# Two matmuls of 256 columns in place of each one of 512, in the query-key and output products of a transformer layer

## The chip, the core and the metric

The kernel runs on one core of one Trainium2 chip. The metric is device time in microseconds, from runs of the whole program. The profile of one execution gives the times inside it. The core has TensorE (matmuls, "PE", and its weight loads, "PEld"), VectorE ("DVE"), ScalarE ("ACT"), GpSimd ("POOL") and SyncE ("SP", which issues the transfers).

## What is computed

The token stage makes 1024 values for each of 64 rows and 32 channels from complex powers. A class token goes ahead of the 64 rows, so there are 65 rows of 1024 for each channel. Then come attention over the features of each token, and a linear layer with its low-rank updates, both behind a layer norm and with a residual:

```python
h = tok_ref(A_abslog, A_phase, x, 1024)                 # 32 x 64 x 1024
h = concatenate([broadcast(cls_tok), h], axis=1)        # 32 x 65 x 1024
q, k, v = (einsum('bse,edh->bsdh', layernorm(h), W) + b for W, b in ...)
scores = einsum('bsde..', q, repeat(k)) / sqrt(32)      # per token, 32 x 32
h = h + (softmax(scores) @ repeat(v)).reshape(..., 1024)
n = layernorm(h)
h = h + n @ W.T + bias + sum_e w_e * (n @ A_e.T) @ B_e.T
```

## The kernel before

**Work and tiles.** The 65 rows are cut into 17 groups of 128 tokens (four rows of 32 channels; group 0 is the class token). Weights are made once at the start: means are taken out of them, and each weight matrix is split into a high part of type fp32r and the low rest (`wh`, `wl` for the queries, keys and values, `fh`, `fl` for the output, whose low-rank updates are merged into it). Each group's activations, turned so that features lie on partitions, are split in the same way into `hh` and `hl`.

**The products.** `passes` (L795 on) lists the matmuls of one product. For each of eight feature chunks it takes `hh` against the high and the low weights, and then, for each chunk, `hl` against the high weights: 24 matmuls, all accumulated into one tile in PSUM. The activation chunk (128 x 128) is the stationary operand and the weight rows are the moving one. L802 is the line that issues each of them. The query-key product has 512 columns into `Q[:, 0:512]`, the value product 256 columns into `Q[:, 512:768]`, and the output product two halves of 512 columns into `F`. So a group has 24 + 24 + 48 matmuls of this kind. 512 columns of fp32 fill one bank of PSUM.

**The order.** Every engine has a program of its own, written out by hand, with semaphores between them. `start` does groups 0 and 1 in part. Then `step(i)` is run for i from 1 to 17. It holds the output product of group i-1, the scores and attention of group i, and the token stage and the query-key and value products of group i+1. Steps 1 and 2 and steps 15 to 17 are written out, and the steps between them are a loop of two steps, run six times. In a step, TensorE does this in order:

```python
output_first(i - 1, 1 - u)              # 24 matmuls of the first half, 2 of the second
scores(i)                               # into T
run(second_half(1 - u)[F1_FIRST:F1_SECOND])     # 14
h_transposed(i + 1, scored=True)        # the token stage, into T
run(second_half(1 - u)[F1_SECOND:]).then_inc(s["f1_done"], 1)   # 8
h_by_token(i + 1, 1 - u)                # transposes, into HT
queries_keys_hi(i + 1, 1 - u); queries_keys_lo(i + 1, 1 - u)    # 16 + 8
attention(i); values_first(i + 1, 1 - u)        # 14 of the values
attention_turned(i); values_second(1 - u)       # 10 of the values
```

**What the other engines do around it.** VectorE takes the query-key product out of PSUM (L988), normalises the attention (L1013, L945) and turns it (L1018), adds it to the residual (L1027, L1030), makes the low parts (L975, L1033), takes the maximum and the difference of the scores (L1001, L1002) and the finished output rows (L1046). ScalarE copies the token stage out (L721), rounds to the high part (L723, L763) and does the exponential. GpSimd spreads the queries for the scores (L662), after they have been turned through DRAM by two transfers. TensorE waits for these by semaphore at the places named.

Of the kernel before, what the change touches and what calls it, by code (L numbers as in the profile page):

```python
# [34 lines left out]
K = L // P  # L35
# [88 lines left out]
def tower(nc, x, modes, cls, wq, wkv, bq, bkv, wt, fbias, fa, fb, gates, const, maps, out):  # L124
    ctx = ExitStack()
    with ctx:
# [440 lines left out]
        with nc.Block() as block:  # L567
# [227 lines left out]
            def _(pe):  # L795
                mm = nc.tensor.matmul

                def passes(dst, w, hi, lo, cols):


                    of = [(hh[w], k, a) for k in range(K) for a in (hi, lo)] + [(hl[w], k, hi) for k in range(K)]
                    return [lambda n=n, t=t, k=k, a=a: mm(dst, t[:, k, :], a[:, k, cols], start=(n == 0), stop=(n == 3 * K - 1))  # L802
                            for n, (t, k, a) in enumerate(of)]

                def run(group):
                    for one in group:
# [14 lines left out]
                def h_by_token(n, w):  # L821
# [5 lines left out]
                    m.then_inc(s["trans_done"], 1)  # L827

                queries_keys = lambda w: passes(Q[:, 0:QK], w, wh, wl, slice(0, QK))

                def queries_keys_hi(n, w):
# [5 lines left out]
                def queries_keys_lo(n, w):  # L837
                    pe.wait_ge(s["lo_done"], n + 1)
                    run(queries_keys(w)[2 * K:]).then_inc(s["qk_done"], 1)

                value_passes = lambda w: passes(Q[:, QK:QKV], w, wh, wl, slice(QK, QKV))

                def values_first(n, w):
# [29 lines left out]
                def attention_turned(n):  # L873
# [8 lines left out]
                    mm(OTOK[:, :], perm, ot[:, :], start=True, stop=True).then_inc(s["otok_done"], 1)  # L882

                second_half = lambda w: passes(F[:, 512:1024], w, fh, fl, slice(512, 1024))

                def output_first(n, w):
# [263 lines left out]
```

## Time and profile before

| | |
|---|---|
| median of 3 runs | 552.5 us (552.33 to 552.61) |
| span of the profiled execution, first to last instruction | 551.1 us |
| PE busy | 494.3 us, 90% of the span, 3440 matmuls |
| PEld busy | 396.0 us, 3440 weight loads |
| DVE, ACT, POOL busy | 428.3, 203.7 and 250.2 us |
| mean granted TensorE clock | 0.960 |
| chain that ended last | PE 71%, DVE 10% |

The span is 1.4 us shorter than the median time; the profiled execution has no other time than its span. Busy times are unions of what an engine did, and matmuls overlap in them: a matmul's duration is longer than the distance between the starts of two that follow each other. The granted clock is given as a share of 2.4 GHz, and 0.50 is 1.2 GHz.

### The profile page before, as it was taken

What the parts mean: (1) busy time and instruction counts of PE and PEld (TensorE: products, weight loads), DVE (VectorE), ACT (ScalarE), POOL (GpSimd) and SP (SyncE); (2) the same over time, 40 slices, a digit from 0 to 9 for tenths busy, and PEclk for the clock granted to TensorE, in tenths of its full rate; (3) what the DMA queues carried; (4) which work ended last, traced back from release to release, by engine and by line L of the source; (5) the groups of instructions that cost most, each with busy time, mean ns of one, the idle gap of its engine ahead of it and who ended that gap; (6) DMA issues with size and microseconds to landing.
All of it is one profiled execution on the core that took longest, in us unless ns stands there. A gap on an engine that the chain in (4) does not pass through costs nothing.

```text
span 551.1 us, 9473 instructions
## 1 busy us (share of the span) xinstructions
PE 494.3 (90%) x3440; PEld 396.0 (72%) x3440; DVE 428.3 (78%) x520; ACT 203.7 (37%) x261; POOL 250.2 (45%) x172
## 2 busy tenths in 40 slices
PE   0805997969999999999999999999999999999976
PEld 0302555758888888888888888888888888888854
DVE  5999998887778786877787777878787868776771
ACT  1111444533252624344343525351625344343410
POOL 5838664675171726253453617170716253441301
PEclk9966997979999999999999999999999999999978
DMA  7924200210203031212121120213030212111111
GB/s 288 403 110 155 94 0 10 49 38 11 39 21 78 15 72 35 63 38 48 38 48 42 44 57 29 57 28 76 10 76 24 66 43 48 38 38 39 39 38 40
DMA packets 51669, 34.24 MB, mean 62 GB/s; under 512 B 37538, under 2 KB 46242, under 8 KB 51394
## 3 DMA queue, kind: packets, MB, share of 16 engines
q1 hardware_dynamic: 51648, 33.99, 22.5%
q8 instruction: 12, 0.20, 0.1%
q14 instruction: 9, 0.06, 0.0%
HBM read 21.00 MB, written 12.98 MB: 62 GB/s over the span
## 4 chain that ended last, share of the span: by engine, by line
PE 71%; DVE 10%; issue 1%; ACT 1%; DVEq 0%
PE F L802 35%; PE Q L802 21%; PE T L857 5%; PE T L817 5%; PE HT L826 3%; DVE qk L988 2%; DVE ot L1018 2%; PE F L880 1%; PE T L882 1%; DVE on L945 1%; DVE fl L1055 1%; DVE rden L1013 1%; DVE E L1046 1%; DVE hl L975 1%; PE F L869 1%
## 5 line engine op out<-in xcount | busy, mean ns | idle before, releaser
L802 PE MATMUL F<-fh,hh 128*128 128x512 f32 x272 | 112.8, 415 | 1.1 <-ACT hh L763 1.1
L802 PE MATMUL F<-fl,hh 128*128 128x512 f32 x272 | 109.1, 401 | 0.0
L662 POOL TENSOR_TENSOR QA<-qkc,cst 128x1024 f32<-128x1024 f32 x17 | 41.7, 2450 | 130.6 <-DMA qkc<-qk_scratch 130.6
L802 PE MATMUL Q<-wh,hh 128*128 128x256 f32 (+1 forms) x272 | 94.0, 364 | 0.0
L802 PE MATMUL Q<-wl,hh 128*128 128x256 f32 (+1 forms) x272 | 87.5, 340 | 0.0
L802 PE MATMUL F<-fh,hl 128*128 128x512 f32 x272 | 71.7, 406 | 0.0
L763 ACT ACTIVATE hh<-hw 128x512 fp32r<-128x512 f32 x34 | 21.5, 633 | 132.4 <-DVE hw L1027 130.9
L802 PEld LDWEIGHTS F<-fh,hh 128*128 128x128 f32 x272 | 52.5, 193 | 14.9 <-ACT hh L763 1.5
L802 PEld LDWEIGHTS F<-fl,hh 128*128 128x128 f32 x272 | 52.4, 193 | 11.1
L802 PEld LDWEIGHTS F<-fh,hl 128*128 128x128 f32 x272 | 51.2, 188 | 11.6
L802 PEld LDWEIGHTS Q<-wh,hh 128*128 128x128 f32 x272 | 51.9, 191 | 7.2 <-ACT hh L723 0.2
L802 PEld LDWEIGHTS Q<-wl,hh 128*128 128x128 f32 x272 | 52.0, 191 | 6.3
L1046 DVE SCALAR_TENSOR_TENSOR E<-F,stat,htok 128x512 f32<-128x512 f32 x34 | 38.6, 1135 | 20.7 <-PE F L802 19.1
L802 PE MATMUL Q<-wh,hl 128*128 128x256 f32 (+1 forms) x272 | 53.7, 340 | 0.0
L749 ACT ACTIVATE VB<-vt,cst 128x256 f32<-128x256 f32 x68 | 51.6, 758 | 5.5 <-DVE vt L995 3.8
L655 POOL TENSOR_TENSOR stat<-stat,half 128x1 f32<-128x1 f32 x17 | 13.2, 775 | 88.0 <-DVE stat L957 88.0
L954 DVE BATCH_NORM_STATS2 bn<-htok 128x6 f32<-128x512 f32 x68 | 47.2, 695 | 2.8 <-ACT htok L729 0.5
L737 ACT ACTIVATE KB<-qkc,cst 128x256 f32<-128x256 f32 x68 | 34.7, 510 | 36.2 <-DMA qkc<-qk_scratch 34.6
L802 PEld LDWEIGHTS Q<-wh,hl 128*128 128x128 f32 x272 | 43.1, 192 | 6.2
L670 POOL TENSOR_TENSOR htok<-htok,ffn_bias 128x1024 f32<-128x1024 f32 x17 | 40.7, 2394 | 1.3
L1001 DVE TENSOR_REDUCE mx<-T 128x32 f32<-128x1024 f32 x17 | 20.8, 1225 | 24.2 <-PE T L857 24.2
L1008 DVE STREAM_TRANSPOSE ET<-E 128x1024 f32<-128x1024 f32 x17 | 21.2, 1245 | 19.5 <-ACT E L756 19.5
(142 smaller groups left out, 843.5 us busy)
## 6 DMA issues: line engine op xcount, KB each, us to landing
out_rows<-E SPq DMA_DIRECT2D x64, 128.0 KB
qk_scratch<-qk SPq DMA_DIRECT2D x17, 256.0 KB, 3.2
qkc<-qk_scratch SPq DMA_DIRECT2D x17, 256.0 KB, 2.7
stage<-in_wt SPq DMA_DIRECT2D x2, 2048.0 KB, 14.2
ring<-in_wq SPq DMA_DIRECT2D x8, 512.0 KB, 8.3
wsum<-in_wkv SPq DMA_DIRECT2D x1, 2048.0 KB, 21.5
xc<-in_x SPq DMA_DIRECT2D x32, 64.0 KB, 2.4
lora_a<-in_fa SPq DMA_DIRECT2D x1, 1024.0 KB, 5.1
```

Source lines behind the costliest of these rows:

```text
L662: g.tensor_tensor(QA[:, :, :, :], qkc[:, 0, :, :].unsqueeze(2).to_broadcast([P, B, R, D]), mask_q.unsqueeze(1).unsqueeze(3).to_broadcast([ ...
L670: g.tensor_tensor(t, t, ffn_bias[:, :], ALU.add).then_inc(s["h2b_ready"], 1)
L737: m = a_.activation(KB[:, :, q, :], qkc[:, 1, :, :], ACT.Copy, scale=mask_k[:, q:q + 1])
L749: m = a_.activation(VB[:, :, r, 0:G], vt[:, :, :].rearrange("p g n -> p n g"), ACT.Copy, scale=mask_v[:, r:r + 1])
L763: a_.activation(hh[w][:, ks, :], hw[w][:, ks, :], ACT.Copy).then_inc(s["hi2_done"], 1)
L802: return [lambda n=n, t=t, k=k, a=a: mm(dst, t[:, k, :], a[:, k, cols], start=(n == 0), stop=(n == 3 * K - 1)) for n, (t, k, a) in enumera ...
L817: m = mm(T[:, 256 * r:256 * r + 256], qm[:, r, :, :].rearrange("p a b -> p (a b)"), pm[:, r, :, :].rearrange("p k c -> p (k c)"), start=Tr ...
L857: m = mm(T[:, P * b:P * b + P], QA[:, b, :, :].rearrange("p r d -> p (r d)"), KB[:, b, :, :].rearrange("p s e -> p (s e)"), start=True, st ...
L954: link(v.bn_stats(stats[:, 6 * i:6 * i + 6], t[:, 4 * i:4 * i + 4, :].rearrange("p k a -> p (k a)")))
L1001: link(v.tensor_reduce(mx[:, :], sc, AX_X, ALU.max))
L1008: signal(v.transpose(ET[:, :, :].rearrange("p n d -> p (n d)"), E[:, :]), "et_ready", n + 1)
L1046: signal(v.scalar_tensor_tensor(E[:, at].rearrange("p (a k) -> p a k", k=K), F[:, at].rearrange("p (a k) -> p a k", k=K), rs2, htok[w][:, ...
```

## The change

Each matmul that `passes` lists becomes one or two matmuls of 256 columns, with the same stationary tile, into the two halves of the same bank. The start flag is set on the first matmul of the product and its first half only, and the stop flag on both halves of the last. The value product has 256 columns and stays as it was. What is returned, and so carries the semaphore, is the last half.

```diff
-                    return [lambda n=n, t=t, k=k, a=a: mm(dst, t[:, k, :], a[:, k, cols], start=(n == 0), stop=(n == 3 * K - 1))
-                            for n, (t, k, a) in enumerate(of)]
+                    def columns(n, t, k, a):
+
+                        for at in range(0, cols.stop - cols.start, 256):
+                            m = mm(dst[:, at:at + 256], t[:, k, :], a[:, k, cols.start + at:cols.start + at + 256],
+                                   start=(n == 0 and at == 0), stop=(n == 3 * K - 1), skip_group_check=True)
+                        return m
+
+                    return [lambda n=n, t=t, k=k, a=a: columns(n, t, k, a) for n, (t, k, a) in enumerate(of)]
```

## Rows read from the trace of the kernel before

**Rows 1.** The page: busy time by engine, and the granted clock in 40 slices.
```profile
PE 494.3 (90%) x3440; PEld 396.0 (72%) x3440; DVE 428.3 (78%) x520; ACT 203.7 (37%) x261; POOL 250.2 (45%) x172
...
PEclk9966997979999999999999999999999999999978
```
**Rows 2.** Windows: stretch, its length, PE busy, granted clock, transfers' share, GB/s.
```profile
120.00:124.00 4.00, 4.00 (x15) 0.50 0.17 59
150.00:500.00 350.00, 349.38 (x2613) 1.00 0.20 45
```
**Rows 3.** The chain that ended last, one step: start us, us, what.
```profile
279.19 6.25 PE F L802 x26
285.44 1.78 PE T L857 x16
287.23 3.27 PE F L802 x14
290.50 1.73 PE T L817 x8
292.23 1.86 PE F L802 x8
...
294.96 5.62 PE Q L802 x24
...
300.79 0.76 DVE qk L988
...
305.13 0.89 PE F L802 x3
```
**Rows 4.** Timeline of PE, query-key product: start us, us, instruction; 16 starts.
```profile
295.03 0.39 PE L802 MATMUL Q<-wl,hh 128*128 128x512 f32 x1
...
298.53 2.03 PE L802 MATMUL Q<-wh,hl 128*128 128x512 f32 x8
```
**Rows 5.** Timeline of PE, value product; twelve starts from the first shown.
```profile
301.53 0.28 PE L802 MATMUL Q<-wh,hh 128*128 128x256 f32 x1
...
301.77 0.28 PE L802 MATMUL Q<-wh,hh 128*128 128x256 f32 x1
...
302.79 0.28 PE L802 MATMUL Q<-wl,hh 128*128 128x256 f32 x1
```
**Rows 6.** Timeline of PE at half clock, values, then output product; four starts.
```profile
121.02 1.91 PE L802 MATMUL Q<-wh,hl 128*128 128x256 f32 x8
122.73 0.63 PE L802 MATMUL F<-fh,hh 128*128 128x512 f32 x1
...
124.01 0.61 PE L802 MATMUL F<-fl,hh 128*128 128x512 f32 x1
```
**Rows 7.** The chain that ended last, from group 16's scores on.
```profile
519.02 1.80 PE T L857 x16
...
520.94 1.24 DVE mx L1001
...
531.67 14.11 PE F L802 x48
```
**Rows 8.** Timelines of POOL, DVE and ACT in the same step; idle time before, in brackets.
```profile
281.98 2.67 POOL L662 TENSOR_TENSOR QA<-qkc,cst 128x1024 f32<-128x1024 f32 x1 [8.39 <-DMA qkc<-qk_scratch]
...
288.52 1.23 DVE L1002 TENSOR_TENSOR E<-T,mx 128x1024 f32<-128x1024 f32 x1
...
293.41 1.06 ACT L723 ACTIVATE hh<-hw 128x1024 fp32r<-128x1024 f32 x1
...
294.19 1.11 DVE L1046 SCALAR_TENSOR_TENSOR E<-F,stat,htok 128x512 f32<-128x512 f32 x1 [0.66 <-PE F L802]
...
300.79 0.75 DVE L988 SCALAR_TENSOR_TENSOR qk<-Q,stat,qkv_bias 128x512 f32<-128x512 f32 x1 [0.51 <-PE Q L802]
```
**Rows 9.** Transfer queues: packets, MB, share of 16 engines; whole span, then 230 to 480.
```profile
q8 instruction: 12, 0.20, 0.1%
...
q1 hardware_dynamic: 25901, 11.29, 19.6%
```

## The prediction

> **What bounds the kernel now.** I read the page's slices first, then the windows, the chain that ended last, and the single matmuls in order of time. TensorE's clock in the slices says which part of the span runs at which level: apart from the first quarter and the last two slices it stands at full speed, and matmuls and weight loads are equal in number, 3440 each [rows 1]. In the middle 350 us the matmul engine is busy for 349.4 us, at a granted clock of 1.00, which is 2.4 GHz [rows 2]. A busy PE need not be a PE at its peak, so the chain has to say whether it also sets the end. It does: one step of the steady state runs from the first output matmul at 279.19 to the next group's at 305.13, 25.94 us, and nearly all of it is PE work. The reader is to see three stretches of output product (26, 14 and 8 matmuls) and one of query-key product (24), and one single gap in which VectorE leads, from 300.79 on, after the query-key product [rows 3]. So what those 72 matmuls of 512 columns take is on the path, step after step.
>
> **What one matmul costs, before and after.** A duration in the rows is no price, because matmuls overlap; the distance between starts is. In the query-key product 15 starts take 298.53 - 295.03 = 3.50 us, 233.3 ns for one of 512 columns [rows 4]. At 2.4 GHz 512 columns are 213.3 ns, so 20 ns of each are something else. The value product is the nearest row to the new form: same line of code, same types, same stationary operands, 256 columns wide. There nine starts take 302.79 - 301.77 = 1.02 us, 113.3 ns for one [rows 5]; 256 columns are 106.7 ns, so 6.7 ns are left over. Two of these are 226.7 ns, **6.7 ns less** than one of 512 columns: the excess grows faster than the width.
>
> **The edit, part by part.**
> The matmul itself: 72 a step become 144. No column is added or dropped; by the value rows each pair saves 6.7 ns.
>
> The weights: "the same weights" doesn't mean that they stay loaded. There are as many loads as matmuls [rows 1], although in these products the high and the low part follow each other with the same stationary tile. So I count one more load for each added matmul. Its cost lies in the 113.3 ns already, since the value product's spacing has one load per matmul in it too.
>
> The start flag is now on the first half only, and the groups alternate between two halves of a bank. No row shows this. Above, I bound it with the slowest spacing of the value product after its first matmul, (301.77 - 301.53) / 2 = 120 ns [rows 5]: a pair would be 240 ns, 6.7 ns dearer than now. Below, with the two-pass matmul into T, 1.73 us for eight of 256 columns, 216 ns for 512 columns streamed [rows 3]: a pair would be 17 ns cheaper. I take 113.3 ns, because it is the row with the same operation, types and width, and it holds for nine starts in a row.
>
> Half clock: while the clock was granted at 0.50 (1.2 GHz) [rows 2], eight matmuls of 256 columns took 122.73 - 121.02 = 1.71 us, 214 ns each, and three of 512 columns 124.01 - 122.73 = 1.28 us, 427 ns each [rows 6]. Two halves cost what the whole does. Nothing is won there.
>
> **How many lie on the path.** Query-key products of groups 2 to 16: 15 x 24 = 360. Output products of groups 0 to 14: 15 x 48 = 720, less five at half clock at the start [rows 6]: 715. Of group 15 only the first 26, because from the last scores on the chain goes through VectorE, not through the 22 matmuls that remain [rows 7]. Of group 16's 48, which take 14.11 us [rows 7], about 33: at full clock all 48 would be 11.2 us, and the 2.9 us beyond that are 15 matmuls at 427 in place of 233 ns. Together 1134. The query-key products of groups 0 and 1 I leave out, since the start has long waits on VectorE; at most they add 39 x 6.7 ns = 0.26 us.
>
> 1134 x 6.7 ns = **7.6 us**. The profiled span is 551.1 us, 1.4 us below the median of 552.5; the sum gives a span of 543.5 and a time of **544.9 us**. A step goes from 25.94 to 25.46 us.
>
> **Does another engine then set the pace?** At each place where PE meets another engine I compare what is spare with what the PE stretch before it loses [rows 8]; the matmul's start is that of the chain [rows 3]. Scores: GpSimd's queries end at 284.65, the first score matmul starts at 285.44; 0.79 us spare, 26 x 6.7 ns = 0.17 taken. Next group's powers, after VectorE's subtraction: it ends at 289.75, the matmul starts at 290.50; 0.75 spare, 14 matmuls take 0.09. The query-key product, after ScalarE's high part: 294.47 against 294.96; 0.49 spare, 8 matmuls take 0.05. VectorE's second rows operation waits 0.66 us for PE and its query-key evacuation 0.51 us; these shrink by 0.15 and 0.16. The weight load ahead of a matmul wants its data sooner than the matmul, by two or three tenths of a us, which leaves the query-key product the least. All stay positive, so the whole 0.48 us per step reaches the end. The VectorE chain from 300.79 keeps its length, and so do the two short waits of PE around it.
>
> **Rivals.**
> *Slower: a fixed price per matmul.* The 20 ns at 512 columns may belong not to the width but to the full bank or to where the product reads, so that cutting leaves them and adds the start of another matmul. The two-pass row gives that: 216 ns against 213.3 of columns, some 3 ns [rows 3]. Then 1134 x 3 = 3.4 us are lost: 555.9 us. It decides as soon as a half takes over 116.7 ns, and its upper end is the 120 ns spacing, 1134 x 6.7 = 7.6 us, 560 us. For it speaks that the spacing at the start of a value product comes to 120 ns. Against it speaks that the value product reads the same tiles, wh and wl, and uses the same stationary operands as the query-key product right before it, and has a third of the excess. I give it 0.10.
> The Trainium skill's page "TensorE: Matmul & The Clock Gate" (Back-to-back issue gap) has this rule: the distance between matmuls is the columns over 2.4 GHz plus about 2.5 ns. By that a pair would be 218.3 ns against 215.8 for one, and the change would cost an estimated 2.8 us. The trace disagrees on both widths, 233.3 and 113.3 ns; the rule fits only the two-pass row.
>
> *No change or a little slower: the loop's code.* Twelve of the steps are a loop of two, run six times. In 230 to 480 us the only queue that moves anything is the data queue; the twelve instruction loads of queue q8 all lie outside [rows 9]. So the body stays where it is. The change makes it longer by 144 matmuls and their loads, about a third. If it no longer stayed, each of five jumps back would wait for code: twelve loads take 0.1% of 16 engines' 551 us, about 0.7 us each, and one or two of them per jump are 4 to 7 us: 549 to 552 us, and more if a jump waits for all of it. Nothing shows that the present size is near a limit. 0.04.
> The page "Runtime: NRT & Kernel Launch" of the Trainium skill (Instruction fetch mechanics) gives TensorE 128 KiB of instruction store, and says that a taken branch outside the loaded window stalls for a fetch. No load inside the loop agrees with a body that fits; how near the new one comes no row here shows.
>
> *Part of the gain is lost to a new wait.* The spare times above are from one step; if the smallest were used up, 14 + 8 matmuls of 72 would gain nothing, 15 x 22 x 6.7 ns = 2.2 us: 547.1 us. 0.06, and it is inside my range.
>
> *Much faster.* If a second half needed no load of its own, or none of the excess, the two-pass row gives 1134 x 17 ns = 19 us: 533 us. Against it speaks the value product: its nine starts mix pairs with the same and with other weights, and come to 113 ns all the same. 0.04.
>
> **How the numbers follow.** The main case, 7.6 us, has 0.76. Its own range is 543.4 to 546.5: rounding of the starts is about 1 ns a pair, 1.1 us, and the half-clock stretches may fall a little differently, each us of them costing 1 - 233/427 = 0.45 us. The full range adds the lost-gain case and the better part of the loop's: 543 to 549.5 us, some 0.82 in all; the slower rival and the much faster one stay outside. A measurement tells about 0.2%, 1.1 us, from no change. Faster: 0.76 + 0.06 + 0.04 and a part of the loop case, 0.86; within 0.2%: 0.03; slower: 0.11.
>
> **What would show it.** Right: matmuls of 256 columns only in these products, with starts 113 ns apart; 1224 more matmuls and as many more weight loads; in the chain 52, 28, 16 and 48 where 26, 14, 8 and 24 stand, some 0.48 us shorter a step; at half clock 427 ns a pair as before; VectorE's wait before the query-key evacuation shorter, not gone. Wrong: a spacing near 117 ns or above (the fixed price), an instruction load between 230 and 480 us, or a PE that waits where none waits now. The sum's weakest step is the spacing of alternating halves of one bank, which rests on a product that writes only one half.

## The result, and the profile after

The changed kernel takes 550.99 us (median of 11 runs, 549.63 to 551.71), the kernel before 552.65 us beside it (11 runs, 552.22 to 554.68). The medians lie 1.7 us apart. The ratio over all runs is 0.9965, with a 95% interval of 0.9955 to 0.9975: 1.9 us faster, a quarter of the 7.6 us that were forecast, and outside the range. The profiled execution of after took 551.5 us, with a span of 549.7.

The page of after, busy time by engine, the granted clock, and the queue that loads code:
```profile
PE 494.8 (90%) x4664; PEld 455.4 (83%) x4664; DVE 429.7 (78%) x520; ACT 203.4 (37%) x261; POOL 251.0 (46%) x172
...
PEclk9965898979999999999999999999999999999978
...
q8 instruction: 15, 0.25, 0.2%
```
Against [rows 1] there are 1224 more matmuls and as many more weight loads, as counted; the clock's slices are the same within a tenth. The same middle stretch (columns as in [rows 2]):
```profile
150.00:500.00 350.00, 349.69 (x3597) 1.00 0.19 45
```
PE is as full as before. So nothing new makes it wait, and the time that didn't come must lie in the matmuls themselves. The chain that ended last, two steps in a row (start us, us, what), answers to [rows 3]:
```profile
226.89 6.31 PE F L805 x52
...
234.99 3.19 PE F L805 x28
...
239.91 1.89 PE F L805 x16
...
242.67 5.47 PE Q L805 x48
...
248.36 0.76 DVE qk L994
...
252.70 6.32 PE F L805 x52
...
260.81 3.19 PE F L805 x28
...
265.72 1.89 PE F L805 x16
...
268.49 5.65 PE Q L805 x48
...
278.71 1.38 PE F L805 x10
```
Compare piece by piece with 6.25, 3.27, 1.86 and 5.62 us of before. The 14 output pairs became shorter, 3.19, as the sum wanted. The 26 and the 8 became **longer**, 6.31 and 1.89. The query-key product is 5.47 in the first of these steps and 5.65 in the next, with the same instructions. The steps are 25.81 and 26.01 us, where 25.94 was and 25.46 was forecast.

The single matmuls show why. PE's timeline of after in the output product of 26 pairs (start us, us, instruction; x2 is a pair):
```profile
279.21 0.40 PE L805 MATMUL F<-fh,hh 128*128 128x256 f32 x2
...
282.04 0.40 PE L805 MATMUL F<-fh,hh 128*128 128x256 f32 x2
```
and in the product of 14 pairs behind the scores:
```profile
287.12 0.39 PE L805 MATMUL F<-fh,hh 128*128 128x256 f32 x2
...
288.93 0.28 PE L805 MATMUL F<-fh,hh 128*128 128x256 f32 x1
```
In the first, 24 starts take 2.83 us, 117.9 ns each; in the second, 16 starts take 1.81 us, 113.1. I call a run of cut matmuls between two other pieces of PE work a train. Through all of after, a train of the output or the query-key product runs at one of **two paces**, once its first few starts are over, and keeps it to its end: 113.4 or 117.8 ns. A pair is then 226.8 ns, 6.5 less than 233.3, or 235.6 ns, 2.3 more. Between 150 and 500 us the mean over all starts is 115.7 ns in the output product, 116.5 in the query-key product and 116.0 in both, 232.1 for a pair: 1.2 ns saved. Times the 1134 pairs of the prediction that is 1.4 us, as much as the span of this execution has less than that of before (549.7 against 551.1). The runs together give 1.4 to 2.5 us (0.0025 and 0.0045 of 552.65); other executions drew other paces, as the experiments show.

At half clock a pair costs 427 ns, as in [rows 6] (PE's timeline, group 16):
```profile
531.37 0.63 PE L805 MATMUL F<-fh,hh 128*128 128x256 f32 x2
531.80 0.63 PE L805 MATMUL F<-fl,hh 128*128 128x256 f32 x2
```
Group 16's 96 halves answer to [rows 7], 14.01 us where 14.11 was; and between 230 and 480 us only the data queue moves anything, as in [rows 9]. VectorE's wait ahead of the query-key evacuation, which was to become 0.16 us shorter, is 0.53 us where 0.51 was [rows 8]: the query-key train of that step is one at 117.8 (chain, timeline of DVE, queues; columns as there):
```profile
530.35 14.01 PE F L805 x96
```
```profile
300.37 0.75 DVE L994 SCALAR_TENSOR_TENSOR qk<-Q,stat,qkv_bias 128x512 f32<-128x512 f32 x1 [0.53 <-PE Q L805]
```
```profile
q1 hardware_dynamic: 25824, 11.28, 19.4%
```

### The profile page after: what moved, and what is told of

Its sections match the earlier page's. It is cut to its first block, busy times and chain, and to the rows that moved or that the text cites. A ratio compares the mean times of both kernels' runs of the same rounds, so it can differ in the third digit from the quotient of the medians.

```text
span 549.7 us, 11921 instructions
## 1 busy us (share of the span) xinstructions
PE 494.8 (90%) x4664; PEld 455.4 (83%) x4664; DVE 429.7 (78%) x520; ACT 203.4 (37%) x261; POOL 251.0 (46%) x172
## 4 chain that ended last, share of the span: by engine, by line
PE 76%; DVE 6%; ACT 1%; issue 0%; DVEq 0%
PE F L805 35%; PE Q L805 24%; PE T L863 5%; PE T L823 5%; PE HT L832 3%; DVE fl L1061 2%; PE F L875 2%; PE F L886 1%; PE T L888 1%; DVE E L1052 1%; DVE ot L1024 1%; DVE qk L994 1%; DVE ET L1014 0%; DVE mx L1007 0%; DVE E L1008 0%
## 5 line engine op out<-in xcount | busy, mean ns | idle before, releaser
L805 PE MATMUL F<-fh,hh 128*128 128x256 f32 x544 | 112.1, 288 | 1.1 <-ACT hh L763 1.1
L805 PE MATMUL F<-fl,hh 128*128 128x256 f32 x544 | 108.9, 282 | 0.0
L805 PE MATMUL Q<-wh,hh 128*128 128x256 f32 x408 | 94.3, 298 | 0.0
L805 PE MATMUL Q<-wl,hh 128*128 128x256 f32 x408 | 87.8, 282 | 0.0
L805 PEld LDWEIGHTS F<-fh,hh 128*128 128x128 f32 x544 | 84.4, 192 | 3.4 <-ACT hh L763 1.5
L805 PEld LDWEIGHTS F<-fl,hh 128*128 128x128 f32 x544 | 84.4, 192 | 0.0
L805 PE MATMUL F<-fh,hl 128*128 128x256 f32 x544 | 71.4, 284 | 0.0
L805 PEld LDWEIGHTS Q<-wh,hh 128*128 128x128 f32 x408 | 67.9, 191 | 1.6 <-DVE wl L1067 0.3
L805 PEld LDWEIGHTS Q<-wl,hh 128*128 128x128 f32 x408 | 68.1, 191 | 0.5
L805 PE MATMUL Q<-wh,hl 128*128 128x256 f32 x408 | 53.6, 282 | 0.0
```

Source lines behind the costliest of these rows:

```text
L805: m = mm(dst[:, at:at + 256], t[:, k, :], a[:, k, cols.start + at:cols.start + at + 256], start=(n == 0 and at == 0), stop=(n == 3 * K - 1 ...
```

## The experiments

The question is what sets a train's pace. The theories were: its place in the program (each train has its pace, so cutting only the right trains would give more than cutting all); the alternation between two halves of a bank; the weight load, which each half has to itself; the four-byte operands; and a draw that differs from execution to execution. All kernels but the repeats and two others give the helper a width, 512 unless told otherwise:
```
-def passes(dst, w, hi, lo, cols):
+def passes(dst, w, hi, lo, cols, width=lambda n: 512):
...
-    for at in range(0, cols.stop - cols.start, 256):
-        m = mm(dst[:, at:at + 256], t[:, k, :], a[:, k, cols.start + at:cols.start + at + 256],
+    for at in range(0, cols.stop - cols.start, width(n)):
+        to = min(at + width(n), cols.stop - cols.start)
+        m = mm(dst[:, at:to], t[:, k, :], a[:, k, cols.start + at:cols.start + to],
```
Where an interval is given the kernel before ran in turns on the same chip.

**One product alone.** q_only cuts the query-key product, f_only both halves of the output product.
```
+queries_keys = lambda w: passes(Q[:, 0:QK], w, wh, wl, slice(0, QK), lambda n: 256)              # q_only
...
+first_half = passes(F[:, 0:512], w, fh, fl, slice(0, 512), lambda n: 256)                        # f_only
+second_half = lambda w: passes(F[:, 512:1024], w, fh, fl, slice(512, 1024), lambda n: 256)       # f_only
```


> Only the query-key product is cut into 256 columns; the output product keeps 512. Theory A, two paces: a train of 256-column matmuls runs at 113.3 or at 117.8 ns a start, and which one it is shows in the kernel before as the texture of the 512-column starts, even (233, 233, 234) or alternating (231, 236). The query-key product was even in every step there, so all of its trains run at 113.3: 15 x 24 x 6.7 ns = 2.4 us saved, 550.2 us, ratio 0.9957. Theory B, the mean of 115.9 belongs to the form: 360 x 1.5 ns = 0.5 us saved, 552.1 us, ratio 0.999.

> Only the output product is cut; the query-key product keeps 512. Theory A, two paces fixed as in the kernel before: the trains of 26 and of 8 were alternating, so they run at 117.8 and lose 2.2 ns a pair; the train of 14 was even and gains 6.7 ns a pair: per step 14 x 6.7 - 34 x 2.2 = 19 ns, 0.3 us in all, 552.3 us, ratio 0.9995. Theory B, a mean of 115.9: 774 x 1.5 ns = 1.2 us saved, 551.4 us, ratio 0.998.

q_only took 551.55 us against 552.67, ratio 0.9974 (0.9963 to 0.9984); f_only 551.25, ratio 0.9971 (0.996 to 0.9982). Each product alone gains a little, and neither is the one that loses. In the profiled f_only the output trains of 26, 14 and 8 pairs are at 113.4 in 8, 7 and 8 of 15 steps, so even the place that the expectation gave the slow pace has both.

**Only the trains that were fast.** q_f14 cuts the query-key product and the 14 pairs behind the scores, and leaves the 26 and the 8 whole; f26_f8 does the opposite in the output product, and leaves the query-key product whole.
```
+second_half = lambda w: passes(F[:, 512:1024], w, fh, fl, slice(512, 1024),
+                               lambda n: 256 if F1_FIRST <= n < F1_SECOND else 512)   # q_f14
...
+                               lambda n: 512 if F1_FIRST <= n < F1_SECOND else 256)   # f26_f8
+first_half = passes(F[:, 0:512], w, fh, fl, slice(0, 512), lambda n: 256)             # f26_f8
```


> Cut are the query-key product and the 14 matmuls of the output product between the scores and the next group's powers, the two trains that were even in the kernel before. Theory A: both run at 113.3, 15 x 38 x 6.7 ns = 3.8 us saved, 548.8 us, ratio 0.9931, faster than the whole change. Theory B: 570 x 1.5 ns = 0.9 us, 551.8 us, ratio 0.9985. If the pace is drawn anew when the timing of a step moves, it lies between.

> Cut are only the trains of 26 and of 8 matmuls of the output product, those whose starts alternated (231, 236) in the kernel before. Theory A, that texture is the state in which a cut train runs at 117.8 ns: 15 x 34 x 2.2 ns = 1.1 us lost, 553.7 us, ratio 1.002. Theory B, every cut train draws its pace anew at the mean of all runs so far, some 115.6 ns: 15 x 34 x 2.1 ns = 1.1 us saved, 551.5 us, ratio 0.998.

q_f14 took 549.83 us, ratio 0.9946 (0.9928 to 0.9964). That looked like the theory of the place. Then f26_f8, which cuts the trains that were slow and was to be slower for it, took 549.81, ratio 0.9941 (0.9927 to 0.9954). A step of its chain:
```profile
329.60 6.12 PE F L806 x52
...
337.50 3.26 PE F L806 x14
...
342.49 1.83 PE F L806 x16
...
345.19 5.60 PE Q L806 x24
```
The 26 pairs, 6.31 in the step of after above, are 6.12 here, and the 8 are 1.83: both fast now. In 13 of the 15 steps each of the two runs at 113.4. A fixed pace for each place is refuted.

**The changed kernel again.** after_again is the changed kernel unedited.

> The changed kernel once more, unchanged. Theory R, the pace of a train is set by when it starts against something that runs on its own: other steps have other paces in this execution, and the time lies within the 549.6 to 551.7 us seen so far. Theory S, it is set by the program: the same trains of the same steps run at 113.3 and at 117.8 ns as in the first profile.

It took 549.65 us in its one run. The step that was shown of after, in the chain of this execution:
```profile
226.32 6.10 PE F L805 x52
...
234.21 3.30 PE F L805 x28
...
239.23 1.83 PE F L805 x16
...
241.94 5.67 PE Q L805 x48
```
The same instructions have every pace turned round: 6.10, 3.30, 1.83 and 5.67 where 6.31, 3.19, 1.89 and 5.47 stood. So the program alone does not fix the pace. It differs from execution to execution, and within one as well: twelve of the steps are six turns of one loop, and in after the 26 of the body's first step are at 113.4 in three of its turns and at 117.8 in the other three. A pattern is shared all the same: in every steady step of every profile in which all trains are cut, the 14 behind the scores have the opposite pace of the 26 and the 8.

**The halves of the bank.** outer_halves keeps the cut and writes first one half of the bank, then the other, within each call of `run` (8, 8, 8 and 2 matmuls in the 26, 14, 8, and 16 and 8 in the query-key product).
```
 def run(group):
-    for one in group:
-        m = one()
+    for of_one_half in zip(*group):
+        for one in of_one_half:
+            m = one()
```


> The changed kernel, but in each run of matmuls all first halves come before all second halves, so that starts no longer alternate between the halves of a bank and the stationary tile changes with nearly every matmul. If alternating halves of a bank cost something, all trains come to 113.3 ns and the time to 545 us. If not, both paces are there as before, 550 to 552 us.

550.0 us, ratio 0.9944 (0.9921 to 0.9968), with both paces in its trains: 26, 14 and 8 are fast in 11, 4 and 11 steps. Nearly all neighbouring matmuls now write the same half, and the stationary tile changes with every second or with each of them, and both paces remain. The prediction's weakest step was the alternation of halves; it is not that.

**The weight load.** half_load_512 and half_load_256 load and write half of the 128 tokens in all products of this line, the value product too (the other 64 are left out), whole and cut.
```
+        m = mm(dst[0:64, at:to], t[:, k, 0:64], a[:, k, cols.start + at:cols.start + to],
```


> The changed kernel, with 64 instead of 128 stationary columns in all products of this line; the products of the other 64 tokens of a group are left out. Theory L, a train of 256-column matmuls goes at the pace of its weight loads, which at 128 columns come every 111.7 ns at best: with loads half as long the columns set the pace, 107 to 110 ns, and the two paces become one; a step loses 72 x 14 to 19 ns and the time falls to some 532 to 538 us, if no other engine steps in. Theory M, both paces belong to the moving side: starts stay 113.3 or 117.8 ns apart, 550 to 552 us.

> The kernel before, with 64 instead of 128 stationary columns in all products of this line; the products of the other 64 tokens are left out. If the 20 ns by which 512 columns exceed 213.3 also come from the weight load, which runs beside them, starts go from 233.3 to some 214 to 222 ns and the time to 533 to 542 us. If they belong to the moving stream alone, starts stay at 233.3 ns and the time at 551 to 552.5 us.

half_load_256 took 558.35 us, half_load_512 550.62, before 552.56. PE's timeline of half_load_256 in the output product, then of half_load_512 in the query-key product:
```profile
281.99 0.40 PE L806 MATMUL F<-fl,hh 128*64 128x256 f32 x2
...
284.85 0.40 PE L806 MATMUL F<-fl,hh 128*64 128x256 f32 x2
```
```profile
294.44 0.40 PE L806 MATMUL Q<-wl,hh 128*64 128x512 f32 x1
...
297.70 0.40 PE L806 MATMUL Q<-wl,hh 128*64 128x512 f32 x1
```
24 starts in 2.86 us are 119.2 ns, 14 in 3.26 are 232.9. The load's record is shorter, 134 ns where the changed kernel has 188, but the cut matmuls did not become faster: they became slower, and the whole ones hardly moved. If a train simply went at the pace of its loads, half_load_256 would have been the fastest kernel.

The load has a part in the pace all the same, for the two paces are gone. In half_load_256 every train runs at 119.0 ns, and so do the uncut value trains of half_load_512, here from 300.86 on, eleven starts in 1.31 us:
```profile
300.86 0.28 PE L806 MATMUL Q<-wh,hh 128*64 128x256 f32 x1
...
302.17 0.28 PE L806 MATMUL Q<-wl,hh 128*64 128x256 f32 x1
```
The load records with all 128 columns point the same way. In the trains at 113.4 of after, after_again, after_side and outer_halves no load takes over 188 ns; in those at 117.8 nearly a third of the loads take 191 to 193. What is cause and what effect here, and why 64 stationary columns are slower than 128, is left open.

**Narrower and unequal pieces.** quarters cuts each matmul into four of 128 columns, w384 into 384 and 128 (the width in all three calls).
```
+lambda n: 128   # quarters
+lambda n: 384   # w384
```


> Both products in four matmuls of 128 columns. Theory L, a weight load has to end before the next matmul starts and takes 110 to 115 ns: starts of 128 columns are 109 to 118 ns apart although their columns are 53 ns, so 512 columns cost 436 to 472 ns and the time rises by 1134 x 203 to 239 ns = 230 to 270 us, to 780 to 825 us. Theory C, the spacing is columns plus a fixed price of 3 to 7 ns: 57 to 60 ns apart, 512 columns cost 226 to 241 ns, 545 to 562 us.

> Both products cut into 384 and 128 columns. Theory F, two limits side by side: columns with an excess that grows by 6.7 ns with each further 128 columns (384 columns: 160 + 13.3 = 173 ns), and a floor of 111.7 ns for any matmul, from the quarters. Then a pair costs 285 ns against 233.3, 1134 x 52 ns = 59 us more, 605 to 620 us. Theory G, the price is per 512 columns streamed however they are cut: 233 to 236 ns a pair, 552 to 555 us.

quarters took 833.65 us, w384 610.69 (one run each; before 552.67 and 552.49). PE's timelines, of quarters with x4 for one old matmul, of w384 with x2:
```profile
400.07 0.61 PE L806 MATMUL F<-fh,hh 128*128 128x128 f32 x4
...
403.20 0.61 PE L806 MATMUL F<-fl,hh 128*128 128x128 f32 x4
```
```profile
290.06 0.45 PE L806 MATMUL Q<-wh,hh 128*128 128x384 f32 x2
...
291.49 0.45 PE L806 MATMUL Q<-wl,hh 128*128 128x384 f32 x2
```
28 starts of 128 columns in 3.13 us are 111.8 ns, where the columns alone are 53: here a matmul with its own full load costs **some 112 ns**, with a quarter of the columns nearly as much as with a half. In w384 five pairs take 1.43 us, 286 ns each, 53 more than one of 512. That is what the expectation made of 112 ns for the small piece and 173 for the large one, but the starts do not divide so: 224 to 231 ns behind a piece of 384, 57 to 60 behind one of 128. How the 53 ns divide is not shown. 1134 x 53 ns = 60 us; 58 were measured. The fast half, 113.4 ns, thus stands barely above what a row of four-byte matmuls in quarters costs with a load each; the change put each half right at that edge. (In quarters 1134 x (447 - 233) ns = 242 of 281 us. Of the other 39, 15.6 lie ahead of the first output product, which starts at 138.35 us where 122.73 was, as the products of groups 0 and 1 are cut too; some 20 are what group 16's product adds beyond its share in the sum, 41.24 us where 14.11 was, as at half clock its starts are 213 ns apart. Its body is longer still, and here four loads of code do fall between 250 and 700 us, but the steps are all 41.2 us long.)
```profile
q8 instruction: 4, 0.07, 0.1%
```
The change's own body, about a third longer than before, ran with none. The Trainium skill ("Runtime: NRT & Kernel Launch", Instruction fetch mechanics) gives TensorE 128 KiB of instruction store. A longer body that runs without a load agrees with that.

**Two-byte operands.** bf16_512 and bf16_256 read only the upper halves of the operands' words, in all products of this line and at the same distance in memory (the lower halves are left out), whole and cut.
```
+        m = mm(dst[:, at:to], t[:, :, :].bitcast(mybir.dt.bfloat16)[:, k, 1::2],
+               a[:, :, :].bitcast(mybir.dt.bfloat16)[:, k, 2 * (cols.start + at) + 1:2 * (cols.start + to):2],
```


> The kernel before, with both operands of all products of this line read as bf16 (the upper two bytes of each value, at a step of four bytes); the lower halves are left out of the products. If the 20 ns of excess come with streaming four-byte operands, starts of 512 columns come to 214 to 218 ns, and the time falls by some 1134 x 17 = 19 us to 531 to 536 us. If they don't, starts stay at 233 ns and the time at 551 to 553 us.

> The changed kernel with both operands read as bf16 in the same way. If the two paces come with four-byte operands, there is one pace, and it is the larger of 107 to 110 ns (columns) and 111.7 ns (the floor in the quarters, if that holds for bf16 too): the time is 2 to 9 us above that of the uncut bf16 kernel, so that cutting costs. If not, starts are 113 and 118 ns apart as before.

544.21 and 542.68 us, one run each; before 552.49. PE's timelines, whole and then cut:
```profile
292.00 0.39 PE L806 MATMUL Q<-wl,hh 128*128 128x512 bf16 x1
...
295.18 0.39 PE L806 MATMUL Q<-wl,hh 128*128 128x512 bf16 x1
```
```profile
291.42 0.39 PE L806 MATMUL Q<-wl,hh 128*128 128x256 bf16 x2
...
292.79 0.39 PE L806 MATMUL Q<-wl,hh 128*128 128x256 bf16 x2
```
14 starts in 3.18 us are 227.1 ns, 12 in 1.37 us 114.2 (means over 150 to 500 us: 226.6 and 113.4). Here there is one pace, and cutting neither gains nor loses per column. The weight load is another one too, though: its record is 96 ns long, against 188 (load records of after, then of bf16_256, in 230 to 480 us; shortest, median and longest ns):
```profile
L805 PEld LDWEIGHTS F<-fh,hl x320: 187/188/193, 230.6 to 474.5; 128*128 128x128 f32 x160
L806 PEld LDWEIGHTS F<-fh,hl x309: 96/96/98, 229.9 to 467.8; 128*128 128x128 bf16 x155
```
So the two paces were seen only with four-byte operands and their loads of 128 columns together; what of this brings them, the runs do not separate. The whole matmul lost 6.7 ns here, and about 1 with half the load (232.2 and 232.6 ns in the two products). These kernels also confirm the prediction's count: a pair of 226.6 ns on 1134 places is worth 7.6 us, and 8.3 were measured. The Trainium skill ("TensorE: Matmul & The Clock Gate", Back-to-back issue gap) gives the isolated matmul its columns at 2.4 GHz and some 2.5 ns, an estimated 215.8 here, and a sustained stream of loads and matmuls some 131 ns at 512 columns. The trace has 226.6 even in two bytes, so here neither holds. The prediction told the first rule without saying that it is for the isolated matmul.

**Side by side, and one piece of other work moved.** after_side, q_f14_side and f26_f8_side are the three kernels unedited, in the same rounds. late_scores is the changed kernel with the scores six pairs later in the output product's second half, so that a train of 32 pairs runs ahead of them and one of 8 behind.
```
-F1_FIRST, F1_SECOND, V_FIRST = 2, 16, 14
+F1_FIRST, F1_SECOND, V_FIRST = 8, 16, 14   # late_scores
```


> The whole change, beside the two kernels that cut only every other train. Theory T, neighbouring trains are in opposite states, so that about half of all cut trains run at 117.8 ns: 550 to 551 us, ratio 0.995 to 0.997. Theory N, the kernels that were faster before were so by their chip alone: all three come to the same ratio.

> Only the query-key trains and the trains of 14 are cut. Theory T: ratio 0.994 to 0.995, some 0.002 (1 us) below the whole change of the same call. Theory N: the same ratio as the whole change.

> Only the trains of 26 and of 8 are cut. Theory T: ratio 0.994 to 0.995, some 0.002 (1 us) below the whole change of the same call. Theory N: the same ratio as the whole change.

> The whole change with the scores six matmuls of the output product later: trains of 32, 8 and 8 in place of 26, 14 and 8. If the state of a train changes over where the scores stand between them, the train of 32 keeps one pace from its first to its last start, and the 8 behind the scores have the other. If it changes after a certain number of matmuls or a certain time, the change falls inside the train of 32. The time is up to 1 us longer than the whole change, since VectorE's subtraction is then waited for.

after_side took 549.78 us, ratio 0.9947 (0.9929 to 0.9965); q_f14_side 549.32, 0.9936 (0.9914 to 0.9958); f26_f8_side 550.03, 0.9947 (0.9929 to 0.9965). The intervals lie over one another: cutting a chosen part is not shown to beat cutting all, and no version here beats the changed kernel measurably with the same operands. late_scores was run for its paces. It took 568.92 us, 16 more than before and not the at most 1 us over the whole change that was expected, mostly because PE now waits for VectorE ahead of T. A step of its chain, and the wait over 150 to 500 us (us in total, times, longest us):
```profile
313.16 7.47 PE F L805 x64
320.63 1.80 PE T L863 x16
...
327.12 1.89 PE F L805 x16
```
```profile
PE T L823 <- DVE E L1008: 10.7, 13, 0.9
```
The 32 pairs in one train run at 113.4 throughout (64 starts at 117.8 would be 0.28 us longer), and the 8 behind the scores at 117.8. In all 15 steady steps the pace turns over where the scores now stand (13 times from 113.4 to 117.8, twice the other way). A train thus keeps its pace as long as nothing comes between, and the scores, 16 matmuls of 128 columns, turn it over.

**The sum, kernel by kernel.** For each profiled execution I counted the cut pairs of the 15 steady steps at either pace. The fast ones times 6.5 ns less the slow ones times 2.3 ns stand beside what its span has less than the 551.1 us of before:

| kernel | fast | slow | sum, us | span less, us |
|---|---|---|---|---|
| after | 470 | 610 | 1.7 | 1.4 |
| after_again | 614 | 466 | 2.9 | 3.2 |
| after_side | 682 | 398 | 3.5 | 4.0 |
| outer_halves | 574 | 506 | 2.6 | 1.4 |
| q_only | 264 | 96 | 1.5 | 0.5 |
| f_only | 370 | 350 | 1.6 | 1.2 |
| q_f14 | 498 | 72 | 3.1 | 3.1 |
| q_f14_side | 460 | 110 | 2.7 | 2.2 |
| f26_f8 | 442 | 68 | 2.7 | 3.3 |
| f26_f8_side | 502 | 8 | 3.2 | 2.8 |

The sums follow the spans within 1.2 us. The spans of before alone, with nothing to draw that costs time, lie between 549.7 and 552.7, so no single line should be read more finely. What the table shows is where the gain goes: the changed kernel has twice the cut pairs of q_f14 and f26_f8, and gains no more, since 37 to 56% of them come out slow and give part of it back. Where only every other train is cut, 2 to 19% are slow, in two profiles of each of the two kernels: what is cut around a train bears on its pace, though the time does not show it.

## Why the prediction was wrong

It failed at one step, in its own words: "I take 113.3 ns, because it is the row with the same operation, types and width, and it holds for nine starts in a row." The term of the sum was 6.7 ns for each of 1134 pairs. After has 6.5 for less than half of the steady pairs (470) and -2.3 for the others (610), some 1.2 on the mean of all its starts. The mechanism, a smaller excess at 256 columns, is real, but only at one of two paces. That the time fell at all is because the fast pace gains more than the slow one loses, a balance that the prediction did not weigh.

- **Why the row misled.** Nine starts in a row are one train, and a train keeps its pace from end to end. They were one observation, not nine. In before, the value product's trains all settle at 113.4 after a few starts of 115 to 123 ns, so every train of the trace said the same. In after, the first 14 of the value product, uncut and with the same instructions, run at 117.8 in 9 of 15 steps. The row carried no evidence for trains in another place.
- **The bound that was there.** The 120 ns at the start of a value product [rows 5] was in the text as the upper bound, and read as the rival's price at its worst. It was near the second pace; the point from which the rival decides, 116.7 ns, lies between the two paces. The range left that bound out. From 6.5 ns gained to 2.3 lost on each of 1134 pairs it would have run from 545.3 to 555.3 us, with the measured time inside.
- **What no gain in a bound hid.** A slow query-key train is not made up for: it is followed by VectorE's chain. The slow value trains cost next to nothing: with the other trains at the same paces, the steps of after from 252.63 and from 278.64 us are both 26.01 us long, one with a fast and one with a slow value train. PE's short wait ahead of the transposes behind that chain takes the difference up.
- **The steps that held.** The counts (1224 matmuls and 1224 loads more), 427 ns a pair at half clock, no load of code inside the loop, no new wait. The spare times were hardly put to the test, as the stretches before them shrank by no more than forecast or grew. That the 1134 pairs all lie on the path is borne out by the two-byte kernels and by w384.
- **The rivals.** Neither the fixed price nor the main case came true as a whole: about half of the trains went each way, and 2.3 ns lost on a pair is near the 3 ns of the fixed price. "Much faster" is excluded by quarters: 112 ns is the least that a row of equal matmuls, each with its full load, cost in these products, and the two-pass row's price for a half is 108.
- **What stays open.** What the two paces are physically. Shown is: both came up only with four-byte operands and loads of 128 columns (one pace of 119.0 ns with half the load, one of 113.4 with two-byte operands and their load); neither a fixed place in the program nor the alternation of halves sets them; the scores turn them over; a new execution draws anew. Grouped by what VectorE, ScalarE and GpSimd did at the time, the spacings of after's output product show no pattern either (115.5 to 116.5 ns on the mean in every group of over 20). Whether the draw can be steered wasn't settled: f26_f8 came out nearly all fast in both its profiles (442 of 510 and 502 of 510), but with no more gain.

## What to carry to other kernels

A price read from a run of equal matmuls is one observation per run, however many starts it has: look at many runs, in other places and best in another execution, before multiplying it by a thousand. Where a gain per instruction is 3% of its time, price the change by the slowest spacing that the form has anywhere as well as by the usual one, and let the range reach both. And a cut stops paying where the columns of a piece no longer cover the least that a matmul with its weight load costs, 112 ns in a row of equal ones here: 256 columns, 107 ns, are already at that edge, and 128 are far below it.

## What the runs showed of the hardware

- Matmuls of 256 columns with four-byte operands and a full load each run at 113.4 or 117.8 ns from start to start and keep one pace for a whole train once it has settled; which one differs between executions of the same kernel and between turns of the same loop.
- Before shows the same two conditions in its whole matmuls, without a price: in some trains the starts are all 233 to 234 ns apart (the 14, and the query-key product), in others 231 and 236 by turns (the 26 and the 8), with a mean of 233.3 to 233.5 in both. Only cutting turned the texture into time. And in f26_f8 it is the 14, left whole, that have the second texture; there the neighbours are cut.
- A four-byte matmul of 128 columns with a full load costs 111.7 ns on the mean (quarters), twice its columns' 53, and two-byte operands at 512 columns cost twice the fast 256, 226.6 ns.
- With half the stationary columns matmuls of 256 columns have one pace only, and a slower one, 119.0 ns in both half_load runs. In two bytes they have one pace of 113.4, and a load record of 96 ns instead of 188.
